# A graph network on one core: two of four experts computed inside the edge scores

## The diff under test

The first two experts are computed by a new class `ExpertsAhead` inside the edge scores: the rounds' loop now has a body of 8 rounds, four for each expert, in which three tiles of nodes pass through it, and the answers without gates go to DRAM. The expert stage then has two experts; in each it also loads the answers of one finished expert and adds them to `x` times their gate. The third expert's weights are loaded during the softmax sums into unused space of a big buffer. The scatters are spread anew: the own list ends in the convolution's first stretch, the back list begins in its second (42), goes on beside the experts to 112 (before: 186) and ends beside the soft experts, there with a pace memset of half the size.

```diff
 class Round / rolling: body=DEEP becomes a parameter, `place` is the round's place in the loop's body
@@ expert_mlps
+        wm = [held[0] if held is not None and q == 0 else ...
+                    if done is not None:
+                        rows, room, _ = done[q]
+                        sp.dma_start(nat(room), rows.rearrange("(t p) d -> p t d", p=P)).then_inc(there[q], 16)
...
-                    wait_alone(pe, loaded[q], (i + 1) * 16 * (len(mids) + 1))
+                    if held is None or q:
+                        wait_alone(pe, loaded[q], (i + 1) * 16 * (len(mids) + 1))
...
+                            if done is not None:
+                                dve.wait_ge(there[q], 16)
+                                dve.wait_ge(added, r * U + u + U)
+                                nc.vector.scalar_tensor_tensor(
+                                    out=whole, in0=nat(room)[:, ds(t, 1), :].rearrange("p o d -> p (o d)"),
+                                    scalar=worth[:, ds(t, 1), :].rearrange("p o e -> p (o e)"), in1=whole,
+                                    op0=ALU.mult, op1=ALU.add).then_inc(joined, 1)
@@ edge_scores: hooks in every engine's step
 PE:   spread of the next round; + ahead.early(pe, r); lay_out(0); turn; lay_out(1); + ahead.late(pe, r)
 ACT:  copies of the round;      + ahead.curve(act, r)
 DVE:  ... reduce(1); + ahead.middle(dve, r); rest, next one-hot, third; + ahead.last(dve, r)
 SP:   fetch(n + 3); + ahead.store(sp, n - 3)
+class ExpertsAhead:
+    COUNT, SPAN, TILES, BODY = 2, 3 * P, 3, 8
+    def early(self, pe, r):
+        e, q, p, first, n = self.at(r)
+        if q == 0:
+            self.inner(pe, r, 0)
+            self.inner(pe, r, 1)
+        elif q == 1:
+            self.inner(pe, r, 2)
+            self.inner(pe, r, 3)
+        elif q == 2:
+            self.outer(pe, r, 0)
+        elif r.looped:
+            self.outer(pe, r, 2)
+    def late(self, pe, r):
+        if r.place is not None and r.place % 4 == 2 and r.looped:
+            self.outer(pe, r, 1)
+    def inner(self, pe, r, f):
+        if f >= 2:
+            pe.wait_ge(self.curved, p * 4 + f - 1)
+        elif r.looped or e == 0:
+            pe.wait_ge(self.biased, p * 3 + 2 + f)
+        for k in range(2):
+            mm = nc.tensor.matmul(self.ps[(e + f) % 2][:, 0:n], self.w1[e][:, k, f * P:(f + 1) * P],
+                                  tr(self.src)[:, k, ds(first, n)], start=(k == 0), stop=(k == 1))
+    def outer(self, pe, r, u):
+        for k in range(4):
+            mm = nc.tensor.matmul(self.ps[(e + u) % 2][:, 0:D], self.h[:, k, u * P:(u + 1) * P], self.w2[e][:, k, :],
+                                  start=(k == 0), stop=(k == 3))
+    def curve(self, act, r):
+        for f in (2 * q, 2 * q + 1):
+            wait_alone(act, self.hidden, p * 4 + f + 1)
+            nc.scalar.activation(self.h[:, f, 0:n], self.ps[(e + f) % 2][:, 0:n], ACT.Gelu, bias=self.b1[:, e, f:f + 1])
+    def bias(self, dve, r, u):
+        nc.vector.tensor_tensor(self.answer[:, slot, :], self.ps[(e + u) % 2][:, 0:D], self.b2[:, e, :], ALU.add)
@@ edge_softmax_sums
+                    if b == RING - 1:
+                        for to, what in loads:
+                            sp.dma_start(to, what).then_inc(loaded, 16)
@@ program
-                    gcn_stage(..., paced(158, 214, own_sort), paced(214, own_sort.C, own_sort))
+                    def begin_back(pool):
+                        back_sort.take_up(pool, back_space[:])
+                        back_sort.send(pool, 0, 42, pace)
+                    gcn_stage(..., paced(158, own_sort.C, own_sort), begin_back)
-                    back_sort.take_up(pool, back_space[:])
-                    back_sort.send(pool, 0, 186, pace)
+                    back_sort.send(pool, 42, AT_FIRST, pace)          # AT_FIRST = 112
                     order.write(pool)
-                pace_too = {"back": ... [P, PACE] ...}
+                pace_too = {"back": ... [P, PACE // 2] ...}
-                    back_sort.send(pool, 186, back_sort.C, pace_too)
+                    back_sort.send(pool, AT_FIRST, back_sort.C, pace_too)
```

More of the change, by code:

```diff
@@ L34 @@
 PACE = 320
+AT_FIRST = 112
 EXACT = 2048
@@ L675, with __init__, rolling @@
 class Round:
-    def __init__(self, j, c, rounds, looped):
-        self.j, self.c, self.rounds, self.looped = j, c, rounds, looped
-        self.n, self.slot, self.turn = j * DEEP + c, c % DEEP, j + c // DEEP
+    def __init__(self, j, c, rounds, looped, body=DEEP, first=None):
+        self.j, self.c, self.rounds, self.looped, self.body = j, c, rounds, looped, body
+        self.n, self.slot, self.turn = j * body + c, c % DEEP, j * (body // DEEP) + c // DEEP
         self.there = looped or 0 <= c < rounds
+        self.place = c - first if first is not None else None
     def off(self, o):
-        return Round(self.j, self.c + o, self.rounds, self.looped)
-def rolling(eng, step, rounds):
+        return Round(self.j, self.c + o, self.rounds, self.looped, self.body)
+def rolling(eng, step, rounds, body=DEEP):
+    assert (rounds - 8) % body == 0
     for c in range(-2, 3):
[L692 to L695, removed]
+        step(Round(0, c, rounds, False, body))
+    with eng.Fori(0, (rounds - 8) // body) as j:
+        for k in range(body):
+            step(Round(j, 3 + k, rounds, True, body, 3))
     for c in range(rounds - 5, rounds + 3):
-        step(Round(0, c, rounds, False))
+        step(Round(0, c, rounds, False, body, rounds - 5))
 def build_counts(nc, kit, e, counts, counts16, bufs, beside):
@@ L1800, in __init__, with expert_mlps @@
         self.w, self.kc, self.fc, self.func, self.bias, self.scale = w, kc, fc, func, bias, scale
-def expert_mlps(nc, nm, src, experts, mids, last, bias, gates, x, pick=None, beside=None, stats=None):
+def expert_mlps(nc, nm, src, experts, mids, last, bias, gates, x, pick=None, beside=None, stats=None, done=None, held=None):
     SPAN = U * P
@@ L1811, in expert_mlps @@
     with ExitStack() as c:
-        wm = [[c.enter_context(nc.sbuf_tensor(f"{nm}_w{n}_{q}", [P, m.kc, m.fc * P], F32)) for n, m in enumerate(mids)]
+        wm = [held[0] if held is not None and q == 0 else
+              [c.enter_context(nc.sbuf_tensor(f"{nm}_w{n}_{q}", [P, m.kc, m.fc * P], F32)) for n, m in enumerate(mids)]
               for q in range(2)]
-        wl = [c.enter_context(nc.sbuf_tensor(f"{nm}_wl_{q}", [P, kl, D], F32)) for q in range(2)]
+        wl = [held[1] if held is not None and q == 0 else c.enter_context(nc.sbuf_tensor(f"{nm}_wl_{q}", [P, kl, D], F32))
+              for q in range(2)]
         h = [c.enter_context(nc.sbuf_tensor(f"{nm}_h{n}", [P, m.fc, SPAN], F32)) for n, m in enumerate(mids)]
@@ L1819, in expert_mlps @@
         answer = [c.enter_context(nc.sbuf_tensor(f"{nm}_answer{k}", [P, D], F32)) for k in range(3)]
-        loaded = sems(nc, c, nm, "loaded0 loaded1")
-        multiplied, read, finished, taken, added, left, measured = sems(
-            nc, c, nm, "multiplied read finished taken added left measured")
+        loaded, there = sems(nc, c, nm, "loaded0 loaded1"), sems(nc, c, nm, "there0 there1")
+        multiplied, read, finished, taken, added, left, measured, joined = sems(
+            nc, c, nm, "multiplied read finished taken added left measured joined")
+        assert done is None and held is None or experts == 2
         def experts_loop(eng, body):
@@ L1843, in body @@
                     sp.wait_ge(left, e + 1)
-                    for n, m in enumerate(mids):
-                        sp.dma_start(wm[q][n][:], m.w(at).rearrange("o (k p) f -> p (o k) f", p=P)).then_inc(loaded[q], 16)
-                    sp.dma_start(wl[q][:], last(at).rearrange("o (k p) f -> p (o k) f", p=P)).then_inc(loaded[q], 16)
+                    if held is None or q:
+                        for n, m in enumerate(mids):
+                            sp.dma_start(wm[q][n][:], m.w(at).rearrange("o (k p) f -> p (o k) f", p=P)
+                                         ).then_inc(loaded[q], 16)
+                        sp.dma_start(wl[q][:], last(at).rearrange("o (k p) f -> p (o k) f", p=P)).then_inc(loaded[q], 16)
+                    if done is not None:
+                        rows, room, _ = done[q]
+                        sp.dma_start(nat(room), rows.rearrange("(t p) d -> p t d", p=P)).then_inc(there[q], 16)
                 experts_loop(sp, body)
@@ L1919, in body @@
                             t = j * U + u
+                            if done is not None:
+                                _, room, worth = done[q]
+                                whole = nat(x)[:, ds(t, 1), :].rearrange("p o d -> p (o d)")
+                                dve.wait_ge(there[q], 16)
[4 more added lines that the diff above has]
+                                    op0=ALU.mult, op1=ALU.add).then_inc(joined, 1)
+                                dve.wait_ge(joined, r * U + u + 1)
                             dve.wait_ge(finished, r * U + u + 1)
```

(180 more changed lines are left out.)

## The computation

```python
h = (x_flat @ W_gat).reshape(M, HEADS, NUM_EXPERTS)
e = leaky_relu(a_src[src] + a_dst[dst], negative_slope=0.2)
e_max = segment_max(e, dst, num_segments=M)
ee = exp(e - e_max[dst])
denom = segment_sum(ee, dst, num_segments=M)
alpha = ee / (denom[dst] + 1e-16)
agg = segment_sum(h[src] * alpha[:, :, None], dst, num_segments=M).reshape(M, HEADS * NUM_EXPERTS) + b_gat
scores = _layernorm(agg, ln_gamma, ln_beta).reshape(M, HEADS, NUM_EXPERTS).mean(1)
topk_s, topk_i = top_k(scores, TOP_K)
w = softmax(topk_s, axis=-1)
for ei in range(NUM_EXPERTS):
    g = where(topk_i == ei, w, 0.0).sum(-1)
    hh = gelu(x @ W1[ei] + b1[ei], approximate=False)
    out = out + g[..., None] * (hh @ W2[ei] + b2[ei])
```

## The kernel as it stood

| what | value |
|---|---|
| median of three runs | 6112.72 us |
| profiled execution: time, span | 6110.95 us, 6109.3 us |
| mean granted TensorE clock | 0.837 |
| PE busy (share of the span) | 4559.6 us (75%) |
| DVE busy | 3431.3 us (56%) |
| ACT busy | 1669.5 us (27%) |
| POOL busy | 2360.8 us (39%) |
| DMA | 673.68 MB, mean 110 GB/s |

### Profiler output for the unedited kernel

One profiled execution on the slowest core, in us unless ns is written; L12 is line 12 of the kernel. 1 busy time (PEld: TensorE's weight loads), 2 busy tenths in 40 slices (PEclk: granted clock), 3 DMA queues, 4 the chain that ended last, 5 costly groups with the idle time before them and its releaser, 6 DMA issues. The chain is left out here.

```text
span 6109.3 us, 86221 instructions
## 1 busy us (share of the span) xinstructions
PE 4559.6 (75%) x23040; PEld 3253.8 (53%) x23041; DVE 3431.3 (56%) x7298; ACT 1669.5 (27%) x3845; POOL 2360.8 (39%) x2718
## 2 busy tenths in 40 slices
PE   5876878845549969566669889999999395465568
PEld 1213435634337745354446677768888363355546
DVE  8987883556682345699948634441112333655544
ACT  0864653411102235111100333333222121200022
POOL 0742005547608833677500058401111301477700
PEclk8998999955559989788769989999999597667779
DMA  0002437512120048999847110004333331233300
GB/s 31 2 11 92 165 159 239 181 31 35 26 72 19 8 131 330 320 329 323 255 159 236 59 31 12 11 31 133 102 103 102 97 103 53 75 103 102 99 19 21
DMA packets 392653, 673.68 MB, mean 110 GB/s; under 512 B 115915, under 2 KB 280915, under 8 KB 387819
## 3 DMA queue, kind: packets, MB, share of 16 engines
q1 hardware_dynamic: 295938, 420.30, 21.6%
q0 software_dynamic: 96320, 250.79, 13.2%
q10 hardware_dynamic: 192, 0.15, 0.0%
HBM read 440.60 MB, written 229.81 MB: 110 GB/s over the span
## 5 line engine op out<-in xcount | busy, mean ns | idle before, releaser
L1106 PE MATMUL wsum_a_ps<-wsum_a_hot,wsum_a_rows 128*128 128x128 f32 x1664 | 323.1, 373 | 235.6 <-DMA wsum_a_rows<-table,edge_src 126.9
L1092 POOL DMA_INDIRECT wsum_a_rows<-table,edge_src x416 | 414.6, 997 | 214.2 <-issue 118.5
L2192 POOL DMA_INDIRECT big<-hgt_table,edge_key x416 | 393.6, 946 | 174.3 <-issue 131.3
L1106 PEld LDWEIGHTS wsum_a_ps<-wsum_a_hot,wsum_a_rows 128*128 128x128 f32 x1664 | 296.5, 276 | 262.2 <-DVE big L1133 177.9
L3446 PE MATMUL sagel_ps<-sagel_piece,sagel_high 128*128 128x448 f32 x1050 | 398.4, 379 | 0.8 <-issue 0.8
L3446 PE MATMUL sagel_ps<-sagel_piece,sagel_low 128*128 128x448 f32 x1050 | 384.7, 366 | 0.0
L3390 POOL CAST sagel_piece<-x 128x1792 fp32r<-128x1792 f16 (+1 forms) x75 | 112.8, 1504 | 682.0 <-PE sagel_ps L3446 411.8
L787 PE MATMUL cnt_ps<-cnt_hot_s,cnt_hot_d 128*128 128x512 bf16 x1760 | 318.3, 334 | 66.6 <-DVE cnt_hot_s L769 64.1
L2240 PE MATMUL hgt_s_pq<-big 128*128 x1248 | 227.1, 345 | 169.1 <-DVE hgt_s_tmp L2279 135.3
L2192 POOL DMA_INDIRECT big<-gat_table,own_src x288 | 272.4, 946 | 90.5 <-issue 86.6
L1902 ACT ACTIVATE soft_h<-soft_ps,soft_b,soft_v 128x320 f32<-128x320 f32 x320 | 197.6, 618 | 336.7 <-PE soft_ps L1868 336.7
(11 more groups left out here) (984 smaller groups left out, 11199.0 us busy)
## 6 DMA issues: line engine op xcount, KB each, us to landing
hgt_edge_values<-big SPq DMA_DIRECT2D x104, 512.0 KB
big<-hgt_edge_values SPq DMA_DIRECT2D x104, 512.0 KB, 4.4
x<-counts SPq DMA_DIRECT2D x75, 448.0 KB, 3.3
x<-counts SPq DMA_DIRECT2D x75, 336.0 KB, 2.9
counts<-big SPq DMA_DIRECT2D x25, 832.0 KB, 3.4
counts<-big SPq DMA_DIRECT2D x25, 768.0 KB, 3.2
big<-counts SPq DMA_DIRECT2D x30, 640.0 KB
counts_turned<-big SPq DMA_DIRECT2D x30, 640.0 KB
```

Of the source, the lines that this page charges most:

```text
L1092: nc.gpsimd.indirect_dma_start(rows[n % DEEP][:, u, :], None, table, bass.IndirectOffsetOnAxis(ap=e.src[:, g:g + 1], axis=0)).then_inc(gat ...
L1106: mm = nc.tensor.matmul(ps[r.slot % 2][u][:, k * P:(k + 1) * P], rows[r.slot][:, u, k * P:(k + 1) * P], hot[r.slot % 2][:, u, :], start=Tr ...
L2192: nc.gpsimd.indirect_dma_start(rows[n % DEEP][:, u, :], None, at.table, bass.IndirectOffsetOnAxis(ap=at.index[:, g:g + 1], axis=0)).then_i ...
```

## A guess before measuring

The prediction took GpSimd's gathers (360 us) to bound the score stage and TensorE the expert stage. 6113 - 184 removed + 15 of waits = 5944; it predicted 5945 us, 8 times in 10 between 5920 and 5985.

## Measured

Faster: a run takes 2.9% less time than it did.

The kernel takes 5932.92 us (median of four runs, 5925.76 to 5939.4) where it took 6112.0 us (median of four): 0.9708 of the time before, 95% interval 0.9695 to 0.9721, 179 us less.

A forecast was written before the change was run, and what follows sets the result against it.

The forecast's parts named there:

- VectorE was ruled out beforehand: Score stage: DVE's largest operation there leaves it idle a third of the time, so GpSimd's gathers set the pace.
- GpSimd would still end with the shorter TensorE work: Expert stage: scatters fall from 186 to 70, about 109 us plus the ordering behind them, so GpSimd keeps up.
- The clock: Score stage: TensorE, granted 0.50 before, would get about 0.9 and work 310 us, under 360 us of gathers.
- a clock held at 0.50: Score stage, strongest way to end slower: it takes about 199 us more, kernel 6128 us; chance of slower 0.04.
- The removed time: Expert stage: two experts, 177 us, and the wait for the first weights, 7.9 us after issue; 184 us, all on the path.
- The loads of the finished answers: Expert stage: two loads of 3.2 MB land while the first hidden groups are computed.
- the waits in the score stage: Score stage: waits between the engines would cost some 15 us over the gathers.
- the scatters moved into the convolution: Convolution: these scatters should fit GpSimd's idle time there; no cost was given.

## Review

### Why the prediction was right, and where it was off

The forecast was 5945 us, 168 us less; 5933 was measured, 179 less, inside the range.

**The main cause.** Two experts are 175 us of TensorE work that used to follow the score stage. That stage is paced by GpSimd, which starts 288 gathers one behind the other at 1.25 us each, some 360 us, before and after the change. Two of the four experts now run in time that TensorE spent waiting for gathers: the expert stage fell by 175.2 us and the score stage grew by 3.8. With half of the gathers taken away the score stage of the changed kernel shrank from 354 to 323 us; so the gathers do set it, and the margin under them is only some 30 us. (VectorE was ruled out beforehand because it stands a third of the time there; that is true of its window, 203.66 us busy of 300, and does not follow from the row of its maxima that was named for it.)

**Both halves of the change are needed.** The prediction said that GpSimd would still end with the shorter TensorE work because its scatters there fall from 186 to 70. It did: its last work there starts at 2010 us, and the experts end at 2019. With the experts moved and the scatters left where they were, the kernel took 6155.5 us against 5985.9 for the full change (both with three register masks): VectorE stood 180.7 us at the end of the stage waiting for GpSimd. With the scatters moved and the experts left, it took 6165.7 us against an estimated 6165.5 with neither moved (both with the masks; the estimate is uncertain by some 5 us). Before the change two lists, TensorE's and GpSimd's, were equally long there (last starts at 2187 and 2185 us); shortening GpSimd's alone gained nothing that can be told, and shortening TensorE's alone some 10 us.

**The clock.** The prediction counted on it: 205 us of score work at half clock plus 354 us of experts would have been 559 us, far over the gathers, but a busier TensorE would be granted about 0.9 and work some 310 us. The trace has 261 us in 300, about 308 in the whole stage, at 0.95, TensorE having gone from 57% busy at 0.50 (1.2 GHz) to 87%, and with half of the gathers 90% at 0.99. The Trainium skill, "TensorE: Matmul & The Clock Gate", Part 1, says that the gate sets the rate by how busy the array has lately been, at half or full and nothing between. These rows agree in direction, and a mean of 0.95 is by that rule mostly full with some half. That a clock held at 0.50 would have made the kernel slower was worked out from rows only; no run held it there.

**The removed time.** 184 us were forecast for two experts and the wait for the first weights; 175.2 + 8.2 = 183.4 were measured. The loads of the finished answers, which were to land beside the first hidden groups, held VectorE once for 13.8 us and TensorE not at all: it is busy 175.13 of that stage's 178 us.

**Mis-sized: the waits in the score stage.** The term was 15 us, the measured one 3.8. The engines' waits for each other (VectorE stands 28.5 us at its maxima) fall into time in which the next gathers are under way, and GpSimd itself waits no longer than before: its 288 gathers take 359.6 us from the first to the last start where they took 359.0. What is left lies behind the last gather, from which the last maximum is 15.6 us away instead of 12.3.

**Missed: the scatters moved into the convolution.** The step said that they fit its idle time. They fit by count, but the list now ends in the first block, and GpSimd waits there for all its scatters to land: the block stands 16.9 us at its end where it stood 1.2, and the scores start 9.0 us later behind the counts. Putting these scatters back cut the same wait from 6.6 to 1.2 us in the masked kernels; their times, 7.4 us apart, are too spread to confirm the size. The wait was 16.9 us without the masks and 6.6 with them because, counted from the last matmul of the edge counts, GpSimd sent its first scatter there after 47.5 us instead of 43.5 and its last after 197.9 instead of 193.2, while the other engines were done after 192.0 us instead of 197.5 (198.4 before the change, which is why 15.7 us more of waiting cost only some 9); what shifted them stays open.

**Unexplained.** All that lies behind the experts was 5.9 us shorter in the profiled run. Of this 5.3 us lie in one stretch near the end, between the last matmuls of one late layer and the first of the weighted sums behind it, which takes between 551.1 and 557.2 us in the seven profiles of this case and follows none of the edits, so it looks like spread between executions, though that is not shown; the four runs of the change spread over 13.6 us. It and the smaller growth of the score stage together outweigh the lost 9.0 us, so the forecast came out 12 us too high. That the errors partly cancel is luck: with the waits at 4 us in place of 15 the forecast's sum comes to 5933 us, the measured time, although the lost 9 us are not in it.

### What to carry to other kernels

Where a stage is paced by one engine issuing at a fixed rate, other engines' work can be moved into it nearly free (here 175 us for 3.8), up to the next bound; work out that bound at the clock that the fuller stage will be granted, not at the clock of the idle one. Before shortening a stage on its longest engine, look which other lists end with it: here GpSimd's side work had been fitted to the old length, and had to be spread anew before more than some 10 of the 179 us were gained. When such work is moved, count also the landing of its last transfers, if the block that now ends it waits for them.

### What the runs showed that was not expected

ScalarE loads its table 16 times in the changed score stage, twice in each turn of the loop, at 1283 ns, 20.5 us in all, 8 of them ahead of a plain copy. The Trainium skill, "ScalarE: Activation LUTs", What ACT_TABLE_LOAD costs, gives about 1283 ns for the load itself, which is what the rows have. These loads do not lengthen the stage by more than the 3.8 us above.

A register mask ahead of each wait in a tight chain is not free: in the other attention's sums 832 matmuls took 265.7 us with masks on TensorE's and ScalarE's waits and 232.0 without, 33.7 us or 41 ns for each matmul, and the edge counts grew by 14.4 us.
